# Expert weight pieces that the ring already holds: indirect transfers given rows past the end of the table

**Profile.** The page is one execution under the profiler, slowest core; times in us unless marked ns, Lnnn a source line. Parts: engine busy times, 40 slices in busy tenths (PEclk is TensorE's granted clock), DMA queues, the critical chain, the costliest instruction groups (busy, mean ns, idle before and its releaser), DMA issues.

```text
span 3621.3 us, 83297 instructions; the slowest of 8 cores (3526.1 to 3621.3 us)
## 1 busy us (share of the span) xinstructions
PE 3079.7 (85%) x34274; PEld 1876.0 (52%) x34274; DVE 669.3 (18%) x1092; ACT 2219.9 (61%) x2505; POOL 457.5 (13%) x533
## 2 busy tenths in 40 slices
PE   4589988999999999999998887799698697699850
PEld 3345444555555555555554443476466475477630
DVE  5621111111111111111110005611011011011113
ACT  5689888999999999999998994211011010011100
POOL 1003100000000000000001002322122121122212
PEclk9799999999999999999999998899899898899985
DMA  8985899665555555555557002599999999999958
GB/s 245 301 272 176 165 148 155 137 132 139 140 126 140 139 135 141 133 131 139 124 145 200 2 2 105 160 298 286 222 323 253 231 322 224 234 306 329 272 198 275
DMA packets 162458, 688.80 MB, mean 190 GB/s; under 512 B 60944, under 2 KB 61072, under 8 KB 97968
## 3 DMA queue, kind: packets, MB, share of 16 engines
q0 software_dynamic: 73072, 454.33, 47.1%
q1 hardware_dynamic: 86720, 220.75, 25.7%
q10 hardware_dynamic: 2304, 8.39, 0.6%
HBM read 698.21 MB, written 182.98 MB: 243 GB/s over the span
## 4 chain that ended last, share of the span: by engine, by line
PE 69%; DMA 10%; ACT 9%; issue 6%; DVE 4%; another core or an unknown queue 1%; POOL 0%; DVEq 0%; ACTq 0%; SPq 0%; POOLq 0%
PE psB L635 17%; PE psA L617 16%; PE psA L727 16%; ACT pt L796 8%; PE psK L540 6%; PE psV L548 5%; DMA ring<-wsc,widx 5%; PE psB L748 4%; PE psK L748 2%; PE psV L748 2%; DMA out<-base 1%; PE psK L544 1%; PE psB L698 1%; DMA xst<-x 1%
## 5 line engine op out<-in xcount | busy, mean ns | idle before, releaser
L796 ACT ACTIVATE pt<-psA 128x1024 bf16<-128x1024 f32 x2048 | 1900.5, 1058 | 79.3 <-PE psA L617 65.8
L635 PE MATMUL psB<-vx,pt 128*128 128x65 bf16 x16384 | 864.7, 195 | 28.6 <-DVE cx L1081 13.5
L635 PEld LDWEIGHTS psB<-vx,pt 128*128 128x128 bf16 x16384 | 616.4, 98 | 504.9 <-issue 504.8
L617 PE MATMUL psA<-qt,kt 64*128 64x512 bf16 x4096 | 806.5, 388 | 66.6 <-ACT pt L796 59.6
L727 PE MATMUL psA<-xtb,ring 128*128 128x256 bf16 x5888 | 672.2, 278 | 114.8 <-issue 46.5
L727 PEld LDWEIGHTS psA<-xtb,ring 128*128 128x128 bf16 x5888 | 586.6, 100 | 201.4 <-issue 118.5
L840 ACT ACTIVATE silb<-psA 128x512 f32<-128x512 f32 x184 | 109.8, 597 | 655.2 <-PE psA L727 655.2
L617 PEld LDWEIGHTS psA<-qt,kt 64*128 64x128 bf16 x4096 | 206.9, 92 | 432.4 <-issue 348.8
L540 PE MATMUL psK<-xnTs,wqkv 128*128 128x512 bf16 x1024 | 373.7, 398 | 25.0 <-DVE kt L868 9.5
L548 PE MATMUL psV<-wqkv,xnTs 128*128 128x128 bf16 x4096 | 367.3, 220 | 7.3 <-issue 7.2
L482 POOL DMA_INDIRECT ring<-wsc,widx x276 | 259.4, 940 | 886.5 <-PE psA L727 558.7
(11 more groups left out here) (152 smaller groups left out, 1174.7 us busy)
## 6 DMA issues: line engine op xcount, KB each, us to landing
xnTs<-xnT SPq DMA_DIRECT2D x112, 1024.0 KB
wsc<-gate_up POOLq DMA_DIRECT2D x64, 1024.0 KB, 8.9
xst<-x SPq DMA_DIRECT2D x64, 512.0 KB, 11.8
wsc<-down POOLq DMA_DIRECT2D x32, 1024.0 KB, 8.8
y<-yst SPq DMA_DIRECT2D x46, 512.0 KB
xnT<-xnTs SPq DMA_DIRECT2D x16, 1024.0 KB, 9.2
xs<-zero POOLq DMA_DIRECT2D x1, 11776.0 KB, 51.0
xre<-x SPq DMA_DIRECT2D x16, 512.0 KB, 3.4
```

Of the source, the lines that this page charges most:

```text
L617: mm = E.matmul(psA[:, o:o + 512], kt[p % 2][hh * 64:hh * 64 + 64, kc * 128:(kc + 1) * 128], qt_[p % 2][hh * 64:hh * 64 + 64, qb * 512:(qb ...
L635: mm = E.matmul(psB[:, hh * 512 + j * 65:hh * 512 + j * 65 + 65], pt[:, po:po + 128], vx[p % 2][:, vo:vo + 65], start=(kc == 0 and j == 0) ...
L796: E.activation(pt[:, (g % 4) * 1024:(g % 4 + 1) * 1024], psA[:, (g % 2) * 1024:(g % 2 + 1) * 1024], AF.Exp, bias=EXP_BIAS, scale=0.125).th ...
```

**Starting point.**

| what | value |
|---|---|
| median of 3 runs | 3627.0 us |
| the profiled execution, its time and its span on core 6 | 3622.87 us, 3621.3 us |
| expert stage on core 6, first to last matmul that reads the ring | 2327.1 to 3492.7 us |
| matmuls of the stage: L727, L748 | 5888 of 256 columns, 1472 of 512 |
| L482, ring pieces | 276, GpSimd 259.4 us busy, 940 ns each |
| spans of the 8 cores | 3526.1 (core 3) to 3621.3 us (core 6) |

**Task.**

```python
B, S, D = 2, 8192, 1024; H, K = 16, 64; E, F, TOP_K = 8, 2048, 2
xn   = layernorm(x)
attn = layernorm(xn + softmax(q k^T / 8) v Wo + bo) * gamma + beta     # q, k, v from xn
probs, idx = top_k(softmax(xn @ gate_w), 2);  probs /= sum(probs)
ffn  = sum over the 2 chosen e of probs[e] * ((silu(xn @ gate_e) * (xn @ up_e)) @ down_e)
out  = x + attn + ffn
```

**Change tried.** VectorE compares each block's expert with that of the block before. Where they are equal, it adds 65,536 to the row numbers of the block's 12 pieces, past the last of the table's 12,288 rows; the transfers get the bound `last_row`, and rows past it are passed over with no error. All transfers are still issued, with their waits and semaphores. The first piece of block 1, which has another slot than that of block 0, is always fetched: from there on, the same piece of consecutive blocks has the same slot.

```diff
-N_RO = 38
+N_RO = 41
+last_row = E.to_reg(EXPERTS * 128 * NPIECE - 1)
...
 E.indirect_dma_start(
     out=ring[:, sl * 4 * D:(sl + 1) * 4 * D], out_offset=None, in_=d_wsc,
-    in_offset=bass.IndirectOffsetOnAxis(ap=widx[:, b * NPIECE + pc:b * NPIECE + pc + 1], axis=0)
-).then_inc(d_w[sl], 16)
+    in_offset=bass.IndirectOffsetOnAxis(ap=widx[:, b * NPIECE + pc:b * NPIECE + pc + 1], axis=0),
+    bounds_check=last_row, oob_is_err=False).then_inc(d_w[sl], 16)
...
+E.tensor_copy(ebs[:, 0:1], eb[:, 0:1])
+E.tensor_tensor(out=same[:, 1:NBK], in0=eb[:, 1:NBK], in1=eb[:, 0:NBK - 1],
+                op=ALU.is_equal).then_inc(v_ro, 1)
...
+E.scalar_tensor_tensor(out=ebs[:, 1:NBK], in0=same[:, 1:NBK], scalar=PAST_END, in1=eb[:, 1:NBK],
+                       op0=ALU.mult, op1=ALU.add).then_inc(v_ro, 1)
...
 E.tensor_tensor(out=widx[:].rearrange("p (b s) -> p b s", s=NPIECE),
-                in0=eb[:].unsqueeze(2).to_broadcast([128, NBK, NPIECE]),
+                in0=ebs[:].unsqueeze(2).to_broadcast([128, NBK, NPIECE]),
...
+E.tensor_add(widx[:, NPIECE:NPIECE + 1], eb[:, 1:2], rcon[:, RC_P:RC_P + 1])
```

More of the change, by code:

```diff
@@ L40 @@
 NRING = 12
+PAST_END = 65536.0
 NPC = 12 * EXPERTS
@@ L204, in build_program @@
         eb = at("eb", NBK, F32, ro + 6912)
-        cmpj = at("cmpj", EXPERTS * NJ, F32, ro + 7168)
+        same = at("same", NBK, F32, ro + 7008)
+        ebs = at("ebs", NBK, F32, ro + 7104)
+        cmpj = at("cmpj", EXPERTS * NJ, F32, ro + 9856)
         cmpb = at("cmpb", NBK * EXPERTS, F32, ro + 7424)
@@ L1007, in route_slots @@
                 E.wait_ge(v_ro, n)
-                E.tensor_tensor(out=widx[:].rearrange("p (b s) -> p b s", s=NPIECE),
-                                in0=eb[:].unsqueeze(2).to_broadcast([128, NBK, NPIECE]),
-                                in1=rcon[:, RC_P:RC_I].unsqueeze(1).to_broadcast([128, NBK, NPIECE]), op=ALU.add)
+                E.tensor_copy(ebs[:, 0:1], eb[:, 0:1])
+                E.tensor_tensor(out=same[:, 1:NBK], in0=eb[:, 1:NBK], in1=eb[:, 0:NBK - 1],
+                                op=ALU.is_equal).then_inc(v_ro, 1)
+                n += 1
+                E.wait_ge(v_ro, n)
+                E.scalar_tensor_tensor(out=ebs[:, 1:NBK], in0=same[:, 1:NBK], scalar=PAST_END, in1=eb[:, 1:NBK],
+                                       op0=ALU.mult, op1=ALU.add).then_inc(v_ro, 1)
+                n += 1
+                E.wait_ge(v_ro, n)
+                E.tensor_tensor(out=widx[:].rearrange("p (b s) -> p b s", s=NPIECE),
+                                in0=ebs[:].unsqueeze(2).to_broadcast([128, NBK, NPIECE]),
+                                in1=rcon[:, RC_P:RC_I].unsqueeze(1).to_broadcast([128, NBK, NPIECE]),
+                                op=ALU.add).then_inc(v_ro, 1)
+                n += 1
+                E.wait_ge(v_ro, n)
+                E.tensor_add(widx[:, NPIECE:NPIECE + 1], eb[:, 1:2], rcon[:, RC_P:RC_P + 1])
                 E.tensor_mul(posm[:], posm[:], mask[:]).then_inc(v_ro, 1)
```

**Estimate beforehand.** The prediction took full DMA engines to stall TensorE in the 1166 us expert stage; afterwards 960 us of matmuls + 45 + 25 us of waits make 1030 us, 136 us less, so 3490 us, between 3440 and 3555 us.

**Effect.** Change in run time: -4.9%.

The undisturbed runs took 3435.79 and 3444.43 us, against 3608.21 to 3627.0 us before: a ratio of 0.9513, 95% interval 0.9446 to 0.958, faster. (Runs, and in one experiment cores, on a die that worked at a lower granted clock are left out.) The profiled execution took 3444.43 us; its slowest core is core 1, with a span of 3442.9 us.

A forecast was written before the change was run, and what follows sets the result against it.

The forecast's parts named there:

- the 960 us of its matmuls: Expert stage: undisturbed TensorE matmuls of L727 and L748 make 643 + 317 = 960 us, 41.7 us a block.
- the core's DMA engines were full: Expert stage before the change: 206 us of waits and low clock were put down to transfers through full DMA engines.
- 45 us for changes of expert: Expert stage: seven blocks that change expert cost at most 7 x 13 = 91 us; half was taken, 45 us.
- 37.4 + 17.5 = 55 us of DMA: Expert stage: DMA a block with new pieces asks for, against 41.7 us of TensorE work.
- 25 us for other waits: Expert stage: 25 us allowed for waits that have nothing to do with pieces.
- The 17.5 us a block of the other queue: Expert stage: the queue of mostly transposes takes 33.2% of the engines in 1000 us for 19 blocks, 17.5 us each.
- 97 pieces move, as counted: Expert stage: if every expert has rows, 8 x 12 + 1 = 97 pieces of 276 still move.
- the prediction's way to a slower kernel: GpSimd issues at 4.5 instead of 0.94 us: stage 1242 us, kernel 3703 us; slower by over 2% had chance 0.05.
- The forecast stage: Expert stage after the change: 960 + 45 + 25 = 1030 us, 136 us less.
- the steps cost nothing: Routing: the three added VectorE steps cost nothing that shows.

**Why the prediction was right, and which term was too long.**

**The main cause.** The change removes the moving of 179 of 276 expert weight pieces, and with them the stalls and the low clock of TensorE in the expert stage. With everything else of the change kept and all pieces fetched again, the kernel took 1.0002 of its old time (0.996 to 1.0045). The stage fell from 1165.6 to 963.7 us on the slowest cores, which is the 960 us of its matmuls and under 4 us more.

**Why the pieces had cost that much.** The prediction said that the core's DMA engines were full, with pieces and transposing token loads together. That holds, and neither is too much alone. Without the token loads after the third block, all 276 pieces went by in a stage of 964 us; with plain loads of the same 512 KB a block, in 964 to 968 us, at 333 GB/s. Beside transposing loads the same engines gave 261 GB/s where 338 GB/s are needed. The limit is the core's own: cores that fetched everything beside a neighbour that passed pieces over still took 1130 and 1115 us.

The trace shows which transfers paid. SyncE's transposing loads of the kernel before (core 6) and after the change (core 1), ns min/median/max of the issuing instruction:

```profile
L374 SPq DMA_TRANSPOSE xtb<-xs x23: 3142/30204/47922, 2311.0 to 3353.3; - x23
```

```profile
L377 SPq DMA_TRANSPOSE xtb<-xs x23: 2082/5114/8661, 2338.7 to 3195.4; - x23
```

The issue took 30.2 us in the median among full queues, and 5.1 us once most pieces are passed over. The trace also records each DMA packet: by these records the packets of one load went over 43.0 us in the median before, and over 3.5 us after. Three stretches of the kernel before, core 6, while the packets of a load go, without any, and beside those of the next load, with clock, DMA share and GB/s last:

```profile
2846.20:2889.10 42.90, 27.18 (x192) 19.67 (x190) 3.44 (x5) 2.98 (x5) 6.57 (x7) 0.82 1.18 128
2889.10:2913.70 24.60, 20.69 (x139) 14.21 (x140) 3.31 (x5) 2.88 (x5) 4.50 (x5) 0.81 0.94 356
2913.70:2962.30 48.60, 48.60 (x385) 37.44 (x383) 8.02 (x13) 7.06 (x12) 13.00 (x15) 1.00 1.02 306
```

Beside the first load the core moves 128 GB/s, then 356 GB/s, and 306 GB/s beside the next, so the loss comes in stretches. The DMA share stands at 0.94 to 1.18 throughout: it adds up the times of packets, waiting included, and does not measure the rate. The clock fell to 0.82 and 0.81, a mean between full speed and 1.2 GHz, where TensorE stalled for a part of the stretch, and has 1.00 where it is fed; so the stalls cost time twice.

The Trainium skill (DMA: Bandwidth & Descriptors, Queues, rings and completion order) says that a DMA engine takes turns between its queues packet by packet. By that rule a stream of small packets, each taking turns with a piece's large one, would crawl. The trace agrees: of the 256-byte packets of the token loads before the change (core 6, 2500 to 3200 us) 71% took 15 to 20 ns, 18% took 300 to 400 ns and 7% took 500 to 700 ns, about once and twice the 312 ns of a piece's 8 KB packet in the median; after the change (core 1) 93% took 15 to 20 ns and 0.1% took 300 to 400 ns. The mean was 133 ns before and 29 ns after. A piece's packets hardly changed: 393 and 375 ns in the mean, and 398 ns beside plain token loads (core 5). What a packet waited for is not recorded, nor whether the trace's packets are those of the page, so the turns are read from these times.

**The term that was mis-sized.** The prediction left 45 us for changes of expert, on the ground that a block with new pieces asks for 37.4 + 17.5 = 55 us of DMA against 41.7 us of matmuls, and 25 us for other waits. Both measured close to nothing, 3.7 us together (963.7 - 960): on the slowest core after the change TensorE waits 3.2 us in the stage for anything the profile names:

```profile
PE psB L753 <- DVE hidb L1161: 2.0, 1, 2.0
PE psA L732 <- DVE hidb L1161: 1.2, 1, 1.2
```

The step that failed took a queue's share of the DMA engines in a congested stretch as the price of its transfers. For the pieces the price held: from 2400 to 3300 us after the change their queue took 29.3% of the engines for 84 pieces (88.18 MB), 3.1 us each as before. The 17.5 us a block of the other queue fell to some 6.5 us (15.5% of 900 us for 20 token loads and the stores of 22 blocks), as its small packets were no longer held up. A block with new pieces thus asks for 12 x 3.1 + 6.5 = 44 us, not 55 us, hardly more than TensorE's 41.7 us, and its pieces landed within 24.6 us of their issue. (The 2.8 us a piece and 6.0 us a block that were used ahead of the run with the down pieces passed over are too low: they spread the time over 97 pieces, 12 of which lay in the ring before the stage began, and over 23 blocks, whose first token loads came before it too.)

Yet such prices don't add up the other way either. For a kernel that passes over the down pieces alone they give 216 x 3.1 + 23 x 6.5 = 819 us and no stall at all, and its stage took 1023 us in the mean; its 256-byte packets took 112 ns in the mean again (core 3, 2500 to 3200 us). So the price of a token load depends on what moves beside it. That a short burst beside a transposing load is absorbed by the pieces and tokens fetched ahead, and a lasting one is not, fits both kernels, but was not tried by itself.

**The other terms.** 97 pieces move, as counted: after the change 22,912 more packets are under 512 B, which is 179 x 128. The bound costs GpSimd 49 ns more an issue, far from the 4.5 us of the prediction's way to a slower kernel; that is the price of the bound and not of the rows past it, as the issue took 988 ns (core 1) with all pieces fetched too. The forecast stage was 66 us too long and the forecast time 46 us (3490 against 3444 us), as the stage began 25.7 us later on the new slowest core. The measured times lie at the low end of the range of 3440 to 3555 us, one of the two (3435.79 us) just below it, so luck had a share in the number: the late start, which was not foreseen, brought the time nearer to the forecast. Part of the late start is the spread between cores, 2296 to 2333 us before. Over all cores the start was 2323 to 2325 us in the mean in the four kernels with the added VectorE steps, and 2315 to 2319 us in the kernel before, with seven token buffers and with plain token loads, which lack them. The prediction's view that the steps cost nothing may thus be off by some 7 us; with one execution each, and the path of the delay not tried, this is not shown.

**What stays open.** How many microseconds of the old loss were late tokens and how many late pieces is settled only roughly. In the kernel before (core 6) TensorE's pauses of over 0.7 us between matmuls of the stage add up to 172 us. Some 46 us of them end at the start of a block, 1.5 to 3.1 us behind the last packet of its tokens; most of the others lie within blocks whose tokens were there, which leaves the pieces. Seven token buffers instead of three took 67 of 179 us off the mean stage of the kernel before, and no token was late any more (core 6), but that kernel also stored its results later. How much of the loss each late transfer adds through the lower clock was not taken apart.

**What to carry to other kernels.**

When a DMA share stands at 1 and the rate is far below what the same core moves elsewhere, look for a stream of small packets, here that of a transposing load, beside one of large packets: taking away either one gave back the whole loss here. Price a transfer from a stretch where queues are not full; in a full one, shares and durations hold the waiting. A bound with row numbers past the end is a cheap way to skip a transfer by data, about 1 us of GpSimd and 2.1 us to the signal, when the waits and semaphores have to stay as they are.

**What the runs showed of the hardware that was not expected.**

- Rows past the bound still go through the queue as small packets: 162,458 packets in the whole execution before and after, while those under 512 B rose from 60,944 to 83,856.
- One transposing load of 512 KB a block cost the core about a fifth of its DMA rate in a full queue, 261 against 333 GB/s, where 512 KB by a plain load cost no time that shows: the stage took 964 to 968 us.
- A 256-byte packet's time was not spread evenly beside 8 KB packets: it took 15 to 20 ns, or about once or twice as long as a large packet (71%, 18% and 7% of them).
- Full DMA engines need not stall anything: with plain token loads the DMA share was 0.99 to 1.00 from 2400 to 3200 us on core 5, and TensorE was busy for all of the 800 us.
